# Attention on one core: the weighted sum in two halves, maxima of two heads per operation, and the maxima turned through the scores' banks

### What does this kernel compute?

```python
def _attn(q, k, v):
    scale = 1.0 / math.sqrt(HEAD_DIM)
    scores = jnp.einsum('bqhd,bkhd->bhqk', q, k) * scale
    w = jax.nn.softmax(scores, axis=-1)
    out = jnp.einsum('bhqk,bkhd->bqhd', w, v)
    ...
x = _L0_xcond_ref(...)   # self-attention, cross-attention, feed-forward
x = _L1_xcond_ref(...)   # cross-attention
x = _L2_xcond_ref(...)   # evidence over the context, experts
x = _L3_xcond_ref(...)   # self-attention, masked cross-attention, feed-forward
```

### What was edited?

The weighted sum of a tile is issued in two halves of 256 queries, each after two scores and one pair of pieces. A pair is the pieces of two heads (the two halves of TensorE's rows) in two neighbouring banks, and VectorE reduces both banks in one operation; the ring of pieces is two pairs of banks where it was four banks. VectorE cuts a unit's maxima into the two parts while they are still columns (128 x 16), and TensorE turns both parts at once through a bank of the scores' ring; ScalarE copies the rows out. The turn of a unit stands in the third key tile from the end of the unit before it, and the stream of pairs runs 10 pairs ahead beyond a whole unit. The core of the diff:

```diff
-TURN_AFTER = 3
+LEAD = 10
+TURN_LEAD = 5
+TURN_STEPS = 3
...
-def max_stream(nk):
+def max_pairs(nk):
 
     whole, (_, rest) = piece_keys(nk)
-    out, starts, turns = [], [], {}
+    out = []
     for u in range(NU):
-        starts.append(len(out))
-        pieces = []
         for i in range(HP):
             for qt in range(QT):
-                pieces += [("part", u, i, qt, k, e) for k in range(len(whole)) for e in range(HALVES)]
+                out += [("part", u, i, qt, k) for k in range(len(whole))]
                 if rest and qt == 1:
-                    pieces += [("rest", u, i, 0, len(whole), e) for e in range(HALVES)]
-        for n, piece in enumerate(pieces):
-            out.append(piece)
-            if n == TURN_AFTER - 1 and u:
-                turns[u - 1] = len(out)
-                out.append(("turn", u - 1))
-    turns[NU - 1] = len(out)
-    out.append(("turn", NU - 1))
-    return out, starts, turns
+                    out.append(("rest", u, i, 0, len(whole)))
+    return out, len(out) // NU
...
+    turn_step = [(u - 1) * KT + KT - TURN_STEPS for u in range(NU)]
+
+
+    def turn_turn(u):
+        return u + (HG * turn_step[u] + HALVES if u else 0)
+
+    def score_turn(h):
+        return h + 1 + sum(HG * turn_step[u] + HALVES <= h for u in range(1, NU))
...
+        mcols = sb("mcols", [P, 2, PARTS, items], F32R)
+        mparts = sb("mparts", [PARTS * items, 2, P], F32R)
...
-        mxp = ctx.enter_context(nc.psum_tensor(f"at{m.uid}_mxp", [P, 4, CH], F32))
+        mxp = ctx.enter_context(nc.psum_tensor(f"at{m.uid}_mxp", [P, 2, HALVES, CH], F32))
...
+            return mxp[:, (h - LAST) % 7 // 2, (h - LAST) % 7 % 2, :] if (h - LAST) % 7 < 4 else scores[:, (h - LAST) % 7 - 4, :]
+
+        def turn_before(h):
 
             if h < LAST:
-                return h - 3
-            return h - 7 if h - LAST >= 7 else LAST - 1 if h - LAST >= 4 else -1
+                return score_turn(h) - 3
+            return score_turn(h - 7) if h - LAST >= 7 else score_turn(LAST - 1)
...
+            def take_pair(n):
+
+                what, u, i, qt, part = stream[n]
+                g = u % NG
+                pe.wait_ge(s_mt.sem, s_mt.at(n - 1))
+                if n == u * PER_UNIT:
+                    pe.wait_ge(s_q[u % QRING].sem, s_q[u % QRING].at(16 * LOADS * (u // QRING + 1)))
+                    pe.wait_ge(s_k[g // 2].sem, s_k[g // 2].at(16 * LOADS))
+                for t in range(1 if what == "part" else QT):
+                    for e in range(HALVES):
+                        rows = slice(HALF_ROWS * e, HALF_ROWS * e + MAX_ROW)
+                        if what == "part":
+                            key, width = whole[part]
+                            last = pe.matmul(mxp[:, n % 2, e, 0:width], qst[rows, u % QRING, i, qt * P:(qt + 1) * P],
+                                             kst[rows, g, i, key:key + width], start=True, stop=True)
+                        else:
+                            last = pe.matmul(mxp[:, n % 2, e, t * rest:(t + 1) * rest],
                                              qst[rows, u % QRING, i, t * P:(t + 1) * P],
                                              kst[rows, g, i, rest_key:nk], start=True, stop=True)
                 last.then_inc(s_mx.sem, 1)
+
+            def turn(u):
+
+                r = turn_turn(u)
+                pe.wait_ge(s_m2.sem, s_m2.at(u + 1))
+                pe.wait_ge(s_p.sem, s_p.at(r - 2))
+                pe.transpose(scores[0:PARTS * items, r % 3, 0:P],
+                             mcols[:, u % 2, :, :].rearrange("p a n -> p (a n)").bitcast(F32), m.ident[:, :]
+                             ).then_inc(s_st.sem, 1)
...
+            def weigh(G, half):
+
                 U, s = divmod(G, KT)
                 g = U % NG
                 r = tile_rows(nk, s)
-                pe.wait_ge(s_p.sem, s_p.at(HG * (G + 1)))
-                if s == 0:
-                    pe.wait_ge(s_acc.sem, s_acc.at(U))
+                queries = slice(half * CH // 2, (half + 1) * CH // 2)
+                if half == 0:
+                    pe.wait_ge(s_p.sem, s_p.at(score_turn(HG * G + HG - 1) + 1))
+                    if s == 0:
+                        pe.wait_ge(s_acc.sem, s_acc.at(U))
                 for j in range(HG):
-                    last = pe.matmul(acc[32 * j:32 * j + 2 * DH, :], vst[0:r, s, g * HG + j, :],
-                                     probs[0:r, G % 2, j, :], start=(s == 0), stop=(s == KT - 1))
-                last.then_inc(s_av.sem, 1)
+                    last = pe.matmul(acc[32 * j:32 * j + 2 * DH, queries], vst[0:r, s, g * HG + j, :],
+                                     probs[0:r, G % 2, j, queries], start=(s == 0 and half == 0),
+                                     stop=(s == KT - 1 and half == 1))
+                if half == 1:
+                    last.then_inc(s_av.sem, 1)
...
+                if n == PER_UNIT + TURN_LEAD:
+                    pe.wait_ge(s_tk.sem, s_tk.at(KT))
+                    turn(0)
+                take_pair(n)
+                if n % 2 == 1 and t < KT:
...
-                end = min(FIRST + (G + 1) * PER_UNIT // KT, len(stream))
                 if s == 0:
                     pe.wait_ge(s_mi.sem, s_mi.at(32 * (U + 1)))
-                odd = 1
-                if n < end and stream[n][0] != "turn":
-                    odd = 1 - stream[n][-1]
-                for j, pieces in ((odd, 2), (1 - odd, 0), (2 + odd, end), (3 - odd, 0)):
+                for j in (1, 0, 3, 2):
                     score(U, s, j, h).then_inc(s_st.sem, 1)
                     order.append(j)
                     h += 1
-                    for _ in range(min(pieces, end - n)):
-                        take_piece(n)
+                    if j % HALVES and n < len(stream):
+                        take_pair(n)
                         n += 1
+                    if G and j == 0:
+                        weigh(G - 1, 0)
+                    if j == 0 and G in turn_step[1:]:
+                        turn(turn_step.index(G))
                 if G:
-                    weigh(G - 1)
-            weigh(NU * KT - 1)
+                    weigh(G - 1, 1)
+            for half in range(2):
+                weigh(NU * KT - 1, half)
...
+            def save_max(u):
+                if u > 1:
+                    act.wait_ge(s_mo.sem, s_mo.at(16 * (u - 1)))
+                act.wait_ge(s_st.sem, s_st.at(turn_turn(u) + 1))
+                nc.scalar.copy(mparts[:, u % 2, :], scores[0:PARTS * items, turn_turn(u) % 3, 0:P]
+                               ).then_inc(s_p.sem, 1)
+
+            save_max(0)
             for G in range(NU * KT):
                 U, s = divmod(G, KT)
                 r = tile_rows(nk, s)
                 act.wait_ge(s_av.sem, s_av.at(G - 1))
                 for h in range(HG * G, HG * G + HG):
-                    act.wait_ge(s_st.sem, s_st.at(h + 1))
+                    if h == HG * G + HALVES and G in turn_step[1:]:
+                        save_max(turn_step.index(G))
+                    act.wait_ge(s_st.sem, s_st.at(score_turn(h) + 1))
...
+            def max_of_pieces(u):
+                dve.wait_ge(s_mt.sem, s_mt.at((u + 1) * PER_UNIT))
+                nc.vector.reduce_max(mmax[:, u % 2, :, :], mpart[:, u % 2, :, :, :], AX).then_inc(s_nm.sem, 1)
+
+            def high_part(u):
+                dve.wait_ge(s_nm.sem, s_nm.at(u + 1))
+                dve.wait_ge(s_st.sem, s_st.at(turn_turn(u - 2) + 1 if u > 1 else 0))
+                nc.vector.tensor_scalar(mcols[:, u % 2, 0, :], mmax[:, u % 2, :, :].rearrange("p e n -> p (e n)"), -1.0,
+                                        None, ALU.mult).then_inc(s_m1.sem, 1)
+
+            def low_part(u):
+                dve.wait_ge(s_m1.sem, s_m1.at(u + 1))
+                nc.vector.scalar_tensor_tensor(out=mcols[:, u % 2, 1, :],
+                                               in0=mmax[:, u % 2, :, :].rearrange("p e n -> p (e n)"), scalar=-1.0,
+                                               in1=mcols[:, u % 2, 0, :].bitcast(F32), op0=ALU.mult,
+                                               op1=ALU.subtract).then_inc(s_m2.sem, 1)
+
             for n in range(len(stream)):
-                what, u, *at = stream[n]
-                if what == "turn":
-                    dve.wait_ge(s_mx.sem, s_mx.at(n + 1))
-                    if u > 1:
-                        dve.wait_ge(s_mo.sem, s_mo.at(16 * (u - 1)))
-                    nc.vector.tensor_scalar(mparts[:, u % 2, 0, :], mxp[0:items, n % 4, 0:P], -1.0, None, ALU.mult
-                                            ).then_inc(s_m1.sem, 1)
-                    dve.wait_ge(s_m1.sem, s_m1.at(u + 1))
-                    nc.vector.scalar_tensor_tensor(out=mparts[:, u % 2, 1, :], in0=mxp[0:items, n % 4, 0:P], scalar=-1.0,
-                                                   in1=mparts[:, u % 2, 0, :].bitcast(F32), op0=ALU.mult,
```

(102 more changed lines are left out.)

### What did one profiled run look like?

One profiled execution on the slowest core, in us unless ns is written; L12 is line 12 of the kernel. 1 busy time (PEld: TensorE's weight loads), 2 busy tenths in 40 slices (PEclk: granted clock), 3 DMA queues, 4 the chain that ended last, 5 costly groups with the idle time before them and its releaser, 6 DMA issues. The chain is left out here.

```text
span 4572.6 us, 64606 instructions
## 1 busy us (share of the span) xinstructions
PE 4243.4 (93%) x24280; PEld 2095.5 (46%) x24280; DVE 3462.5 (76%) x6184; ACT 2823.8 (62%) x5380; POOL 245.6 (5%) x192
## 2 busy tenths in 40 slices
PE   5899999889999898999988999889999987999988
PEld 3433333444444484444446678733333334444447
DVE  5899999489999547999943224579999947999954
ACT  2477777537777643777752324337777762777764
POOL 2000000100000121000010000110000012000012
PEclk8899999989999998999998989989999987999999
DMA  5200000030000003000000010040000004000001
GB/s 190 71 10 12 10 11 9 29 120 13 15 12 12 23 16 116 15 12 12 12 12 29 1 40 1 30 120 12 9 12 12 9 19 131 12 12 15 13 5 39
DMA packets 79333, 143.35 MB, mean 31 GB/s; under 512 B 15629, under 2 KB 33614, under 8 KB 76715
## 3 DMA queue, kind: packets, MB, share of 16 engines
q1 hardware_dynamic: 71144, 119.66, 8.4%
q10 hardware_dynamic: 7878, 19.57, 1.5%
HBM read 94.90 MB, written 44.27 MB: 30 GB/s over the span
## 5 line engine op out<-in xcount | busy, mean ns | idle before, releaser
L906 DVE TENSOR_REDUCE at_mpart<-at_mxp 128x1 f32<-128x512 f32 x4352 | 2706.9, 683 | 220.4 <-PE at_mxp L787 207.5
L879 ACT ACTIVATE at_probs<-at_scores 128x512 f32<-128x512 f32 (+1 forms) x4377 | 2277.8, 607 | 618.2 <-PE at_scores L804 616.7
L804 PE MATMUL at_scores<-qst,kst 64*128 64x512 f32 (+1 forms) x4377 | 1598.0, 450 | 45.9 <-ACT at_probs L879 9.5
L787 PE MATMUL at_mxp<-kst,qst 62*128 62x512 f32 x4352 | 1368.9, 437 | 66.3 <-PEq L472 59.1
L804 PEld LDWEIGHTS at_scores<-qst,kst 64*128 64x128 f32 (+1 forms) x4377 | 719.1, 184 | 1382.4 <-ACT at_probs L879 1277.1
L815 PE MATMUL at_acc<-at_probs,at_vst 128*32 128x512 f32 (+1 forms) x9088 | 1217.9, 608 | 21.8 <-ACT at_probs L879 17.7
L787 PEld LDWEIGHTS at_mxp<-kst,qst 62*128 62x128 f32 x4352 | 723.0, 190 | 223.5 <-DVE at_mpart L906 79.7
L815 PEld LDWEIGHTS at_acc<-at_probs,at_vst 128*32 128x32 f32 (+1 forms) x9088 | 179.3, 108 | 327.8 <-ACT at_probs L879 221.6
L1048 DVE RECIPROCAL op_rd<-op_po 128x16 f32<-128x16 f32 x80 | 18.7, 234 | 210.8 <-PE op_po L1001 210.8
L1742 DVE TENSOR_TENSOR ex_hid_low<-ctxT,ex_hid_high 128x512 fp32r<-128x512 f32 x56 | 38.7, 691 | 138.9 <-ACT ex_hid_high L1677 138.9
L386 POOL TENSOR_SCALAR nm_xn<-x_sb,x_mean_var,nm_rstd 128x256 f32<-128x256 f32 x32 | 41.9, 1319 | 1863.6 <-DVE nm_rstd L367 1863.6
(11 more groups left out here) (232 smaller groups left out, 3735.6 us busy)
## 6 DMA issues: line engine op xcount, KB each, us to landing
q_parts<-pj_parts SPq DMA_DIRECT2D x40, 512.0 KB, 3.9
qst<-q_parts SPq DMA_DIRECT2D x300, 64.0 KB
k_parts<-pj_parts SPq DMA_DIRECT2D x34, 512.0 KB, 3.7
qst<-q_parts SPq DMA_DIRECT2D x300, 32.0 KB
kst<-k_parts ACTq DMA_DIRECT2D x12, 400.2 KB
kst<-k_parts SPq DMA_DIRECT2D x12, 400.2 KB
kst<-k_parts ACTq DMA_DIRECT2D x8, 512.0 KB
kst<-k_parts SPq DMA_DIRECT2D x8, 512.0 KB
```

The lines of the kernel that those rows point to most:

```text
L787: last = pe.matmul(mxp[:, n % 4, 0:width], qst[rows, u % QRING, i, qt * P:(qt + 1) * P], kst[rows, g, i, key:key + width], start=True, sto ...
L804: return pe.matmul(score_bank(h)[0:r, :], kst[rows, U % NG, j // 2, s * P:s * P + r], qst[rows, U % QRING, j // 2, :], start=True, stop=True)
L879: nc.scalar.activation(probs[0:r, G % 2, order[h], :], score_bank(h)[0:r, :], ACT.Exp, scale=1.0 / DH ** 0.5).then_inc(s_p.sem, 1)
L906: nc.vector.reduce_max(mpart[:, u % 2, e, i * QT + qt, part:part + 1], mxp[:, n % 4, 0:whole[part][1]], AX).then_inc(s_mt.sem, 1)
```

### How fast was the old version?

| | before |
|---|---|
| time, median of three runs | 4584.85 us |
| profiled execution, its own time | 4574.38 us |
| profiled execution, span of the trace | 4572.6 us |
| TensorE matmul busy | 4243.4 us (93%) |
| VectorE busy | 3462.5 us (76%) |
| ScalarE busy | 2823.8 us (62%) |
| GpSimd busy | 245.6 us (5%) |
| mean granted TensorE clock | 0.959 of full speed |

### What happened to the run time?

Change in run time: -3.8%.

The kernel takes 4415.93 us, the median of four runs (4410.74 to 4419.31), against 4584.46 us before. The ratio is 0.962, with a 95% interval of 0.959 to 0.965: 168.5 us less. The profiled execution spans 4415.2 us, 157.4 us less than the one of before, at a mean granted TensorE clock of 0.964 of full speed.

The account below looks back on a forecast made before the run. The prediction took TensorE to set the pace before and after: a key tile falling from 2.66 to 2.56 us saves 0.10 x 1136 = 114 us, less 20 for turn and lead, giving 4,490 us, between 4,380 and 4,610.

Parts of the forecast that it names:

- a key tile of 2.66 us as paced by TensorE: Four scores, four pieces and one weighted sum take TensorE 2.66 us a tile, about 3,020 us of the time.
- a hole before the fourth score: The fourth score starts 0.90 us after the second pair, its bank waiting for an exponential; the halves close this hole.
- 0.43 us from the last score to the sum: Gap on TensorE before the weighted sum can begin; with halves paid twice a tile, taking back most of the closed hole.
- 0.33 + 0.43 + 0.52: Half a tile on TensorE: 0.33 us first pair to second, 0.43 to the sum, half sum 0.50 to 0.56.
- the 2.56 forecast: Tile time on TensorE after the change, from a range of 2.52 to 2.64 us; saves 0.10 us a tile.
- the forecast of 95 us: Whole saving forecast: 114 us from the tiles, less 20 for the turn and lead, giving 4,490 us.
- each half sum keeps a fixed time: Half a weighted sum on TensorE takes 0.50 us if it scales, 0.56 if each half keeps some fixed time.
- at worst 0.65: Rival: small matmuls and weight loads set half sums; half 0.65 us, tile 2.82, kernel 4,770 us; slower by over 1%: 0.16.
- VectorE at 2.7 us a tile before and 2.4 after: Maxima on VectorE: 683 ns for 512 columns, 1.21 us for a double one, so 2.4 us a tile against 2.7.
- all 1136 tiles: Tiles counted as 16 x (2 x 16 + 3 x 13) = 1136, each saving 0.10 us, 114 us together.
- 20 us for the turn and its shorter lead: Allowance for the turn on ScalarE and its shorter lead in 80 units, taken off the saving: 20 us.

### Why was the prediction right in its direction and too small?

The main cause of the 168.5 us: the kernel before lost time on TensorE in each key tile, where the fourth of four scores had to wait for a bank until the first exponential was done, and the weighted sum, cut into halves with one put between the scores, fills that wait. The old kernel with this one part of the change took 4469.5 us, 116 us less; the changed kernel with the sum put back whole took 4579.6 us, 6 us less than before, and with both halves together behind the fourth score 4582.4 us.

The prediction said 4,490 us, in a range of 4,380 to 4,610; measured are 4415.9. By its steps:

- It read a key tile of 2.66 us as paced by TensorE, with a hole before the fourth score that waits for an exponential. That held. In the old kernel with the exponentials of two of four heads halved, and TensorE's program untouched, the fourth score started 0.21 us sooner and the kernel took 4353.1 us.
- It charged 0.43 us from the last score to the sum, twice a tile, and called this what "takes most of it back". This is the step that failed. The 0.43 us belongs to a score with which TensorE starts anew, as the fourth one did after its wait. Where a score follows another matmul without a gap, as the second of each half does now, the half sum comes 0.33 us after it. Company is not what counts: in the last units, where two scores start side by side right after a half sum, the next half sum comes after 0.43 us again (2238.70 to 2239.13 in the trace of after). A half of the tile is 0.34 + 0.33 + 0.57 us, where the forecast had 0.33 + 0.43 + 0.52: 0.20 us less a tile for this term and 0.12 more for the others. So a tile takes 2.48 us instead of the 2.56 forecast, and 0.08 x 1136 = 91 us is more than the 73 us by which the forecast of 95 us fell short.
- It feared that each half sum keeps a fixed time, which would make it 0.56 us, at worst 0.65. Both halves one behind the other took 1.00 us, as the whole sum did, so the cut is free; apart they take 0.57 us each, 0.14 us more in all, as TensorE goes over from sum to scores twice.
- It held VectorE at 2.7 us a tile before and 2.4 after, from mean durations. Successive maxima overlap, so their mean does not add up: 2706.9 us over 4352 maxima is 0.62 us each, 2.49 a tile; where the sum was put back whole, 2581.0 us over 2176 double ones is 1.19 us, 2.37 a tile. The saving is 0.12 us a tile, not 0.3, and as VectorE was not the pace, the changed kernel with single maxima took only 10 us more (4426.3); that shows at the starts of the five attentions (232 us from first piece to first score, against 221) and not in the units (40.25 us against 40.24). That TensorE would set the pace was right.
- It counted all 1136 tiles. The 71 tiles of the last units have seven banks and no such hole, and went from 1.96 to 2.24 us: 20 us lost that the forecast did not have. Keeping the sum whole there was not tried.
- It allowed 20 us for the turn and its shorter lead. That term came out: the tile with the turn is longer by 0.25 us (in the trace of after the half with it takes 1.45 us, the next 1.28, others 1.24), where before it took 2.66 us like any other, and 0.25 x 80 = 20 us. The shorter lead costs nothing that shows: the first score of a new unit follows the half sum by 0.57 us, as everywhere. The unit's first half sum does wait 0.33 us, for ScalarE to copy the accumulator out, but its first sum waited as long before (a tile of 2.98 us among those of 2.67).

The Trainium skill, Vector Engine (DVE) Microarchitecture Reference, § 5.2 Measured stream behaviour on trn2, puts an operation with one or two sources at 1.0417 ns a column and about 75 ns after queue overlap. By that a maximum over 512 columns is estimated at 0.61 us and one over 1024 at 1.14; the traces agree nearly, with 0.62 and 1.19 us.

What stays open: the pairs with their order, the turn through the scores' ring and the lead are worth 43 us together: the old kernel with the halves alone took 4469.5 us, the changed kernel with single maxima 4426.3. Some 32 us of that lie in the units: the half tile with the turn went from 1.63 to 1.48 us, one with three pieces from 1.45 to 1.24, and the one with the rest of the keys from 1.69 to 1.45. No run took the three parts one by one.

### What carries over to other kernels?

Where an engine runs a fixed order, look for the instruction that starts late in every round, find what frees its buffer, and put other work into that place before speeding up an engine that merely keeps step. Take a price from a row in which the instruction stands as it will stand after the change: the gap behind a matmul with which the engine starts anew (0.43 us here) is not the gap behind one that follows another (0.33). For operations that overlap on their engine, divide the group's busy time by its count, and count apart the rounds (here the last units) that never had the wait.

### What did the runs show of the hardware that was not expected?

Eight matmuls of 512 columns and sixteen of 256, in four column groups at a time, both hold TensorE for 1.00 us when they stand together. Placed apart, the two halves hold it for 0.57 us each. A sum follows the last score by 0.43 us where TensorE started anew with that score, and by 0.33 us where the score followed another matmul.

Two maxima of 512 columns back to back take 1.24 us, though each is recorded with 683 ns; a double one is recorded with 1.22 us, takes 1.19 us where successive ones overlap, and saves little.
